# Mamba stage: the token mix of batches 2 to 7 moves into round 0, and fewer step-size products are repeated

**Profiler page.** The page is one execution under the profiler, slowest core; times in us unless marked ns, Lnnn a source line. Parts: engine busy times, 40 slices in busy tenths (PEclk is TensorE's granted clock), DMA queues, the critical chain, the costliest instruction groups (busy, mean ns, idle before and its releaser), DMA issues. The chain is left out here.

```text
span 2441.0 us, 17102 instructions
## 1 busy us (share of the span) xinstructions
PE 2136.4 (88%) x5158; PEld 920.4 (38%) x5158; DVE 1719.8 (70%) x2056; ACT 789.0 (32%) x1162; POOL 1239.6 (51%) x544
## 2 busy tenths in 40 slices
PE   8881889989999998898888769798999997989998
PEld 3320333433433333333333323343444442433443
DVE  3657879879979979969978899534389997641000
ACT  2543534444444443443443424113300001302111
POOL 0789869868868868877887988100000003200000
PEclk9895999999989989989979989899999998999999
DMA  6243333333233332332332333001000003494221
GB/s 218 93 132 100 95 118 98 92 114 99 95 107 91 100 114 89 101 117 90 98 92 91 106 96 96 5 0 44 0 0 0 0 0 147 142 340 176 86 86 60
DMA packets 104148, 227.48 MB, mean 93 GB/s; under 512 B 14258, under 2 KB 25322, under 8 KB 97156
## 3 DMA queue, kind: packets, MB, share of 16 engines
q1 hardware_dynamic: 99220, 200.30, 25.8%
q10 hardware_dynamic: 2304, 16.78, 1.7%
q0 software_dynamic: 2544, 9.44, 1.0%
HBM read 201.83 MB, written 24.64 MB: 93 GB/s over the span
## 5 line engine op out<-in xcount | busy, mean ns | idle before, releaser
L361 POOL TENSOR_TENSOR h<-h,c_row 128x1024 f32<-128x1024 f32 x256 | 607.2, 2372 | 208.0 <-DVE h L898 207.8
L355 POOL TENSOR_TENSOR h<-du,b_row 128x1024 f32<-128x1024 f32 x256 | 604.7, 2362 | 107.0 <-PE ps L553 106.2
L898 DVE TENSOR_TENSOR_SCAN h<-ps,h 128x512 f32<-128x512 f32 x512 | 608.7, 1209 | 69.9 <-ACT ps L387 34.9
L387 ACT ACTIVATE ps<-delta,a_neg 128x512 f32<-128x512 f32 x512 | 349.3, 690 | 532.9 <-DVE h L898 532.0
L553 PE MATMUL ps<-h,ident 128*128 128x512 f32 x512 | 273.1, 663 | 24.5 <-POOL h L361 23.1
L553 PE MATMUL ps<-mx,up_w 128*128 128x512 f32 x512 | 248.5, 608 | 48.6 <-DVE m_act L927 48.6
L1622 POOL MEMSET base_f<- 128x128 f32 x1 | 0.2, 205 | 516.1 <-POOLq L1159 516.1
L553 PE MATMUL ps<-m_act,down_w 128*128 128x512 f32 x512 | 242.5, 596 | 2.9 <-DVE m_act L934 2.9
L1641 POOL DMA_DIRECT2D out_dram<-x_in x8 | 5.7, 717 | 330.7 <-DVE x_in L1848 330.7
L553 PEld LDWEIGHTS ps<-mx,up_w 128*128 128x128 f32 x512 | 90.5, 189 | 198.1 <-DVE m_act L927 128.9
L553 PEld LDWEIGHTS ps<-h,ident 128*128 128x128 f32 x512 | 101.3, 208 | 165.9 <-issue 128.3
(11 more groups left out here) (202 smaller groups left out, 2823.6 us busy)
## 6 DMA issues: line engine op xcount, KB each, us to landing
b_row<-bc_dram SPq DMA_DIRECT2D x256, 256.0 KB, 3.1
c_row<-bc_dram SPq DMA_DIRECT2D x256, 256.0 KB, 3.1
tw<-in_tw_dram SPq DMA_DIRECT2D x16, 1024.0 KB, 12.5
own_w<-mixed ACTq DMA_DIRECT2D x16, 1024.0 KB, 8.0
tw<-own_w SPq DMA_DIRECT2D x16, 1024.0 KB, 7.2
x_in<-in_x_dram SPq DMA_DIRECT2D x14, 1024.0 KB, 5.2
out_dram<-x_in POOLq DMA_DIRECT2D x8, 512.0 KB, 7.6
part_w<-base_part POOLq DMA_DIRECT2D x6, 512.0 KB, 6.6
```

The source lines that it names most:

```text
L355: nc.gpsimd.tensor_tensor(h[:, k % TILES], du[:, 2 * half:2 * half + 2, :], spread_over(b_row[:, k % 2, :], 2), ALU.mult)\
L361: nc.gpsimd.tensor_tensor(h[:, k % TILES], h[:, k % TILES], spread_over(c_row[:, k % 2, :], 2), ALU.mult)\
L387: A.activation(ps[:, 2 + i, :], delta[:, r % 2, c, :], ACT.Exp, scale=a_neg[:, c, n:n + 1]).then_inc(scan_scalar.sem, 1)
L898: V.tensor_tensor_scan(v, ps[:, 2 + i, :], v, 0.0, ALU.mult, ALU.add).then_inc(scan_vector.sem, 1)
```

**Old kernel.**

| | before |
|---|---|
| median of 3 runs | 2435.51 us |
| profiled execution's own time | 2443.07 us |
| its span | 2441.0 us |
| TensorE matmul busy | 2136.4 us, 88% |
| VectorE busy | 1719.8 us, 70% |
| ScalarE busy | 789.0 us, 32% |
| GpSimd busy | 1239.6 us, 51% |
| mean granted TensorE clock | 0.938 |

**Reference program.**

```python
B, S, H = 8, 512, 256
h = einsum('bhid,oi,od->bho', x, tok_weighted_sum, tok_weight)    # token mix
h = h + mamba(layernorm(h))          # d_inner 512, 16 states, scan over S
h = h + experts(layernorm(h))        # 16 experts, top 4 in 2 of 4 groups, and a shared one
h = h + attention(layernorm(h))
h = h + modulated_ffn(layernorm(h))

def mamba(x):                        # what the change touches
    x_in, z = split(x @ W_in)
    u = silu(conv(x_in) + conv_b)
    dt, Bm, Cm = split(u @ W_xproj)
    delta = softplus(dt @ W_dt + b_dt)
    h_t = exp(delta * A) * h_(t-1) + delta * u * Bm
    y = (h_t * Cm).sum(states) + D * u
    return (y * silu(z)) @ W_out
```

**Patch.** The mix of batches 2 to 7 is written into steps 0 to 28 of round 0. The high half of x gets a place of its own, in `mx` and in the routing region, which no round uses before the first routing in round 1; it no longer goes through `x_in` or through `h`. The results are copied to `hT` by ScalarE in round 0. In `prep`, the step-size chunks 0 to 2 stay in banks 4, 6 and 7 until the addition, and chunk 3 alone is multiplied again. `prep` and `norm` of round 0 run one step earlier (`FIRST_SHIFT` 3 instead of 4). Two small reductions of the router write to PSUM instead of SBUF. The diff, cut to its core:

```diff
-    x_first_hi = h[:].rearrange("p a b s -> p (a b) s")[:, 0:XC // 2, :]
+    HALF = XC // 2
+    def x_chunk(c):
+        return x_in[:, c, :] if c < HALF else mx[:, c - HALF, :] if c < HALF + HC else sq[:, c - HALF - HC, :]
+    grank_ps = ps[:, 5, 464:464 + 4 * NG]
+    total_ps = ps[:, 5, 480:484]
...
-    FIRST_SHIFT = 4
+    FIRST_SHIFT = 3
+    TOK_AT = {4: 18, 5: 21, 6: 24, 7: 27}
...
     def dt_bank(n, c):
-        return (4, 6, 4, 4)[c] if n else (5, 6, 7, 4)[c]
+        return (4, 6, 7, 4)[c] if n else (5, 6, 7, 4)[c]
     def tok_bank(n):
-        return 0 if n == 1 else 6
+        return (6, 0, 4, 5, 4, 6, 4, 6)[n]
...
 # SyncE, in the loop over r and k
-                    if k == 12 + late and r + 2 < B:
-                        load_x(r + 2, 1)
-                    if k == 17 + late and r + 3 < B:
-                        load_x(r + 3, 0)
+                    if r == 0 and k in (1, 4):
+                        load_x(2 + k // 4, 1)
+                    if r == 0 and k == 3:
+                        load_x(3, 0)
+                    if r == 0 and k == 13:
+                        load_x(4, 0)
+                        load_x(4, 1)
+                    for n in (5, 6, 7):
+                        if r == 0 and k == TOK_AT[n]:
+                            load_x(n, 0)
+                        if r == 0 and k == TOK_AT[n] + 1:
+                            load_x(n, 1)
...
 # ScalarE
+            def keep_first_round(k):
+                if k == 2:
+                    keep_tokens(2)
+                if k == 8:
+                    keep_tokens(3, 0)
+                if k == 12:
+                    keep_tokens(3, 1)
+                for n in TOK_AT:
+                    if k == TOK_AT[n] + 3:
+                        keep_tokens(n)
...
 # TensorE
+            def mix_tokens(n, hi):
+                pe.wait_ge(x_loaded[0], n * 16 + 16)
+                if hi:
+                    pe.wait_ge(x_loaded[1], n * 32 + 32)
+                for c in range(hi * HALF, hi * HALF + HALF):
+                    for o in range(HC):
+                        last = mm(ps[:, tok_bank(n) + o, :], tok_w[:, c, o * P:(o + 1) * P], x_chunk(c), c == 0, c == XC - 1)
+                last.then_inc(tok_tensor.sem, 1)
+            def mix_first_round(k):
+                if k == 0:
+                    pe.wait_ge(prep_vector.sem, prep_vector.at(0, "delta3"))
+                if k < 2:
+                    mix_tokens(2, k)
+                if k in (5, 6):
+                    mix_columns(3, 0, k - 5)
+                if k in (9, 10):
+                    mix_columns(3, 1, k - 9)
+                for n in TOK_AT:
+                    if k == TOK_AT[n]:
+                        mix_tokens(n, 0)
+                    if k == TOK_AT[n] + 1:
+                        mix_tokens(n, 1)
...
 # TensorE, prep
-                    step(0, dt_bank(n, 0))
+                    step(3, dt_bank(n, 3))
                 if k == 8:
                     after_vector("zg2")
                     step(1, dt_bank(n, 1))
-                    after_scalar("abs0")
-                    step(2, dt_bank(n, 2))
                 if k == 9:
-                    after_scalar("abs2")
-                    step(3, dt_bank(n, 3))
-                if k == 10:
                     after_scalar("abs3")
-                    step(0, 4)
-                if 11 <= k <= 13:
-                    after_vector(f"delta{k - 11}")
-                    step(k - 10, 4)
+                    step(0, dt_bank(n, 0))
+                    after_vector("zg3")
+                    step(2, dt_bank(n, 2))
+                if k == 13:
+                    after_vector("delta0")
+                    step(3, dt_bank(n, 3))
...
 # VectorE
-                if 11 <= k <= 14:
+                if k == 12:
+                    step_size(0)
+                    step_size(1)
+                if k in (13, 14):
                     step_size(k - 11)
...
-                    step(V.tensor_reduce(grank, g_gt.rearrange("p t (i j) -> p (t i) j", j=NG), AX.X, ALU.add), "gr")
+                    step(V.tensor_reduce(grank_ps, g_gt.rearrange("p t (i j) -> p (t i) j", j=NG), AX.X, ALU.add), "gr")
...
-                    step(V.tensor_reduce(wsum, mt, AX.X, ALU.add), "ws")
+                    step(V.tensor_reduce(total_ps, mt, AX.X, ALU.add), "ws")
```

More of the change, by code:

```diff
@@ L183, in mamba_and_experts @@
     setup_scalar = Steps(sem("setup_scalar"), ["aexp"])
-    norm_tensor = Steps(sem("norm_tensor"), ["tok_lo", "tok", "mean", "var", "inv"])
-    norm_scalar = Steps(sem("norm_scalar"), ["h", "sq", "std"])
+    tok_tensor = Steps(sem("tok_tensor"), ["lo", "hi"])
+    tok_scalar = Steps(sem("tok_scalar"), ["h"])
+    half_copied = sem("half_copied")
+    norm_tensor = Steps(sem("norm_tensor"), ["mean", "var", "inv"])
+    norm_scalar = Steps(sem("norm_scalar"), ["sq", "std"])
     norm_vector = Steps(sem("norm_vector"), ["xc", "inv", "xn"])
-    prep_tensor = Steps(sem("prep_tensor"), ["x0", "x1", "x2", "x3", "z0", "z1", "xd", "z2", "z3", "dt0", "dt1", "dt2", "dt3",
-                                             "again0", "again1", "again2", "again3"],
+    prep_tensor = Steps(sem("prep_tensor"), ["x0", "x1", "x2", "x3", "z0", "z1", "xd", "z2", "z3", "dt3", "dt1", "dt0", "dt2",
+                                             "again3"],
                         first=["x0", "x1", "x2", "x3", "z0", "z1", "xd", "dt0", "dt1", "dt2", "dt3", "z2", "z3"])
     prep_scalar = Steps(sem("prep_scalar"), ["tap0", "tap1", "thu0", "tap2", "thu1", "tap3", "thu2", "thz0", "thu3", "thz1", "xd", "thz2",
-                                             "thz3", "abs0", "abs1", "abs2", "abs3", "exp0", "exp1", "ln0", "ln1"],
+                                             "thz3", "abs3", "abs1", "abs0", "abs2", "exp0", "exp1", "ln0", "ln1"],
                         first=["tap0", "tap1", "thu0", "tap2", "thu1", "tap3", "thu2", "thz0", "thu3", "thz1", "xd",
@@ L252, in _ @@
         def _(sp):
-            half = XC // 2
+            half = HALF
             def load_x(b, hi):
[L256 to L263, removed]
+                if b:
+                    sp.wait_ge(tok_tensor.sem, tok_tensor.at(b - 1, "hi" if hi or b == 4 else "lo"))
+                x = a["x"][b]
+                if hi:
+                    sp.dma_start(mx[:], x[:, half:half + HC, :]).then_inc(x_loaded[1], 16)
+                    sp.dma_start(sq, x[:, half + HC:XC, :]).then_inc(x_loaded[1], 16)
+                else:
+                    sp.dma_start(x_in[:], x[:, 0:half, :]).then_inc(x_loaded[0], 16)
             for dst, src in (
@@ L324, in _ @@
                         load_c(r - 1, KSTEP - 1)
-                    late = 0 if r else FIRST_SHIFT
-                    if k == 12 + late and r + 2 < B:
-                        load_x(r + 2, 1)
-                    if k == 17 + late and r + 3 < B:
-                        load_x(r + 3, 0)
-                    if k == 17 and r + 3 == B:
-                        sp.wait_ge(norm_tensor.sem, norm_tensor.at(B - 1, "tok"))
+                    if r == 0 and k in (1, 4):
[10 more added lines that the diff above has]
+                            load_x(n, 1)
+                    if r == 1 and k == 2:
+                        sp.wait_ge(tok_tensor.sem, tok_tensor.at(B - 1, "hi"))
                         for dst, name in ((qkv_w, "qkv_w"), (o_w, "o_w")):
                             sp.dma_start(dst, a[name].rearrange("(c p) o -> p c o", p=P)).then_inc(proj_loaded, 16)
+                    late = 0 if r else FIRST_SHIFT
                     if k == 14 + late and r + 1 < B:
@@ L339, in _ @@
         def _(pool):
-            pool.wait_ge(norm_tensor.sem, norm_tensor.at(0, "tok"))
+            pool.wait_ge(tok_tensor.sem, tok_tensor.at(0, "hi"))
             pool.dma_start(down_w[:], a["down"].rearrange("e p o -> p e o")).then_inc(down_loaded, 16)
@@ L351, in input_part @@
                     wait_summed(pool, r - 1, KSTEP + k - TILES)
-                elif k == 0:
-                    pool.wait_ge(norm_tensor.sem, norm_tensor.at(1, "tok"))
                 pool.wait_ge(b_loaded[k % 2], 16 * (r * NS + k // 2 + 1))
@@ L387, in decay, with keep_tokens @@
                     A.activation(ps[:, 2 + i, :], delta[:, r % 2, c, :], ACT.Exp, scale=a_neg[:, c, n:n + 1]).then_inc(scan_scalar.sem, 1)
+            def keep_tokens(n, part=None):
+                act.wait_ge(tok_tensor.sem, tok_tensor.at(n, "lo" if part == 0 else "hi"))
+                if part is None:
+                    A.activation(hT[:, :, tok_cols(n)], ps[:, tok_bank(n):tok_bank(n) + 2, :], ACT.Copy).then_inc(tok_scalar.sem, 1)
+                else:
+                    A.activation(hT[:, part, tok_cols(n)], ps[:, tok_bank(n), :], ACT.Copy)\
+                        .then_inc(tok_scalar.sem if part else half_copied, 1)
+            def keep_first_round(k):
[8 more added lines that the diff above has]
+                        keep_tokens(n)
             def norm(n, k):
-                if k == 13:
```

(107 more changed lines are left out.)

**Effect.** Run time went down by 1.5%.

The changed kernel takes 2401.3 us (median of 4 runs, 2391.55 to 2407.24) against 2436.93 us (now of 4 runs); the ratio is 0.9847 with a 95% interval of 0.9817 to 0.9878, 35.6 us less. The forecast was 2399 us. The profiled executions lie further apart than the medians: the changed one is the fastest of its runs (2391.55 us), the one of before took 2443.07 us. What follows compares stretches inside these two. One thing in the description of the kernel before has to be set right: all four step-size chunks of batches 1 to 7 are multiplied twice there, not one of them; the changed kernel repeats chunk 3 alone.

What follows compares the result with a forecast made beforehand. The middle alternates between TensorE and VectorE limits, GpSimd waiting for sums in TensorE's queue. About 45 us gained in rounds 1 to 6, less 9 us for round 0 loads, nets 36 us less: 2399 us, range 2368 to 2427.

Steps and rivals of the forecast that it cites:

- 45 us gained in rounds 1 to 6: Rounds 1 to 6: TensorE relieved of about 78 us, a little over half counted as time, about 45 us gained.
- 9 us lost in round 0: Round 0: nine more 1 MB loads share the queue with rows GpSimd needs, 1 us allowed a load; matmuls cost nothing.
- Both PSUM sums of the router are short and change little: Router: the two sums written to PSUM are short and change little; no time counted for them.
- the matmuls in front of the state sums set the first half: First half of a round: GpSimd waits for state sums behind other matmuls in TensorE's in-order queue, 52.9 us in 21 waits.
- The size of the relief: TensorE relieved of about 78 us: mix 47 us, step-size products 11 us, shorter step-size waits some 20 us.
- The three products that fall away: Rounds 1 to 6: three of four repeated step-size products go, 1.8 us a round, 11 us in all.
- The third term: TensorE's waits on step-size additions between the repeated products should shrink by some 20 us net.
- A little over half as time, because VectorE and GpSimd are close behind.: Middle of the kernel: of about 78 us relief on TensorE, about 45 us becomes time gained.
- The strongest case against it: VectorE keeps the pace, rounds 1 to 6 gain nothing, nine loads each hold GpSimd about 2 us: 2454 us; slower 0.08.

**Why the prediction came out right, and where its sum was off.**

**Time and direction.** The forecast was 2399 us; the measured time is 2401.3 us, 35.6 us below the kernel before. The forecast was a sum: 45 us gained in rounds 1 to 6 by the moved mix and the shorter step-size part, 9 us lost in round 0, and nothing for the two small sums of the router that go to PSUM. The change without these routing sums is the kernel of that sum, and it took 2405.5 us, 32 us less than the kernel before. The balance held, and not by luck alone; but the terms that it was made of are off, and partly cancel.

**Main cause.** The stretch that got shorter is the first half of rounds 1 to 6 (steps 0 to 15, up to the first gating of the output), 612.60 to 563.69 us in the profiled executions; second halves stayed at 84.8 us. Two parts of the change shorten it, each to about the same level. The medians, in us:

| | routing sums in SBUF | routing sums in PSUM |
|---|---|---|
| mix at its old place, old step-size part | 2436.9 (the kernel before) | 2408.1 |
| mix in round 0, old step-size part | 2420.3 | 2407.4 |
| mix in round 0, new step-size part | 2405.5 | 2401.3 (the changed kernel) |

Alone, the routing sums are worth 29.5 us (ratio 0.9869), the mix and the step-size part together 32 us (0.9868); together they give 35.6 us (0.9847, where the product of the two would be 0.974). The intervals of the four fastest overlap. Both parts shorten the same waits: from 300 to 1330 us the matmuls of TensorE waited 19.4 us for VectorE's step-size additions before, 9.1 us with the routing sums alone, 13.3 us with the mix and the step-size part alone, and 11.3 us with everything. That this is the whole overlap is not shown; the granted clock, below, is another part of it.

**"Both PSUM sums of the router are short and change little" was right only beside the rest.** The reductions are short, 0.22 us. The operations that read them were not: a `tensor_scalar` on 16 elements took 1.92 us in the mean and one on 4 elements 1.57 us in rounds 1 to 7, because from SBUF to SBUF they were held until the GpSimd instruction beside them ended. From PSUM they take 0.17 and 0.16 us, 3.2 us less of VectorE a round. The forecast put at nothing what is, taken alone, the largest part of the change: 29.5 us, against 16.2 us for the mix alone. On top of the mix and the step-size part it adds 4 us, within the noise, and so the omission did the forecast little harm. That was luck: the forecast looked at the sums and not at the operations that read them, and did not say that the parts would overlap. The rows to see it were in the trace of the kernel before: a line whose mean is ten times that of its neighbours of the same shape.

**That the matmuls in front of the state sums set the first half was half right.** The waits it was read from did shrink: GpSimd for TensorE's sums from 52.9 to 21.1 us. But the mix was not only in the way. Part of its matmuls stood between the repeated step-size products, where TensorE would wait for VectorE: with the mix moved and the old step-size part kept, the matmuls' waits for the step-size additions grew from 19.4 to 34.7 us. So the move alone gave 16.2 us, and 0.7 us where the routing sums were in PSUM already. With the matmuls put back at their old places there, the kernel was only 6 us slower, 2413.8 against 2407.4 us, with overlapping intervals.

**The size of the relief.** The forecast took a batch's mix as 16 records of 592 ns, 9.5 us. One matmul of the program is two records, which overlap; the mix of round 2 took 7.13 + 5.40 + 3.70 = 16.2 us. The three products that fall away were counted in the same way, as 1.8 us a round; each is two records, 1.12 us together, so they come to 3.4 us. The third term, 20 us of waits on the step-size additions, was too large: the matmuls' own part fell by 8.1 us, while 27.8 us of waits for ScalarE's square in the norm came up (3.4 us before). TensorE's busy time from the output projection of round 0 to that of round 6 fell by 83.8 us (1011.6 to 927.8), against 78 forecast, the latter made up of products too small and waits that are no busy time.

**"A little over half as time, because VectorE and GpSimd are close behind."** The share came out: without the routing sums, the first halves of rounds 1 to 6 got 44.1 us shorter in the profiled executions (612.6 to 568.5), for 78.5 us less of busy TensorE. The reason is at least in part another. VectorE is busy 86% of those halves and GpSimd 81%, and the clock that TensorE is granted (1.00 is the higher of its two levels, 0.50 the lower) has a price: two first halves of the changed kernel at 0.93 take 92.6 us, two at 0.88 take 96.3 us, with the same work for TensorE and the same VectorE time of 77.9 us. That it costs time is also shown by adding work: five matmuls without use, in a gap of 5.6 us where TensorE waits for ScalarE, made the kernel faster, 2384.9 instead of 2401.3 us. Single executions of the changed kernel go the same way, from 2407.2 us at a mean clock of 0.941 to 2391.6 us at 0.950.

**Round 0.** The forecast allowed 9 us for nine more loads of 1 MB; the round ended 3.3 us later, although the DMA share in 190 to 230 us rose from 0.36 to 0.69. The rows of B and C landed in 3.2 us in the median, before in 3.1.

**The other side.** The strongest case against it was 2454 us: VectorE keeps the pace, so nothing is gained in rounds 1 to 6, and the loads stall GpSimd. It would have needed first halves unchanged and a round 0 some 18 us longer; neither came.

**What stays open.** The step-size part was not run alone, since banks 6 and 7 are free for it only once the mix has gone; beside the routing sums it is worth some 6 us (2407.4 against 2401.3 us), beside the mix without them about 15 (2420.3 against 2405.5 us), and in both cases the intervals overlap. How much of each overlap is the clock and how much the next engine was not separated.

**What to carry to other kernels.**

Before costing a stretch by its big operations, look for small ones whose mean is out of line with their size: here a VectorE operation of 16 elements at 2.2 us was a wait on GpSimd, and one operand in PSUM took it away. Taking work off TensorE can be worth less than the work removed: here part of it had filled waits, which came to light, and in three halves of five the granted clock was lower without it. Read the clock column of the same stretch before and after, and try useful work in the gaps. Parts that shorten the same stretch are tried each alone and each left out, since they may not add up: here 29.5 and 32 us gave 35.6 us together, and a part worth 29.5 us alone was worth 4 us beside the others.

**What the runs showed of the hardware that was not expected.**

A VectorE `tensor_scalar` from SBUF to SBUF, which takes 0.17 us when nothing is in its way, ended within 0.04 us of a GpSimd instruction that ran when it started, twice in each of seven rounds; with its input in PSUM it ran in the middle of one. Added matmuls whose results are not used made the kernel 16 us faster, with a higher granted clock: `means,m_act` behind the filled gap took 1.95 us instead of 3.58.
